# Row loads of the odd heads from Pool's queue, masks ahead of spare work, and the output bias on VectorE

### What does this kernel compute?

```python
x = x + attention(layernorm(x))       # q, k, v projections; softmax(q k^T / 4) v with the band masked out; output projection, bias
x = x + tanh(((layernorm(x) @ weight) @ aux1) @ aux2 + bias)
```

### Which lines change?

The loads for the odd heads of a pair (`e` = 1) move from SyncE to Pool, with semaphores of their own, and TensorE waits for both. VectorE does the masks ahead of the spare work, one unit earlier, adds the output bias itself at four units, and makes both high parts of the second turned chunk ahead of both low parts. Some semaphores are merged, a warm-up beside unit 1 goes, and two places of the tail change their order.

```diff
-WARM_AFTER, WARM_BEFORE_SCORES, WARM_BESIDE = 4, 4, {0: 4, 1: 2}
+WARM_AFTER, WARM_BEFORE_SCORES, WARM_BESIDE = 4, 4, {0: 4}
-    (("turn", 1, 0), (2,) * 4),
-    (("turn", 1, 1), (2,) * 4),
+    (("turn", 1, 0), (1,) * 4),
+    (("turn", 1, 1), (1,) * 4),
 RSQRT_BEHIND = {1: 2, 3: 3}
+FIRST_RANGES_AT = 5
+ADD_BIAS_AT = {43: (0, 0), 44: (0, 1), 66: (1, 0), 67: (1, 1)}
+def masked_at(u):
+    return weighed_at(u) - 2 if lag(u) > 2 else weighed_at(u) - 1
...
         def fast_sync(sp):
-                for e in range(2):
-                    for r in range(len(parts_of)):
-                        ...
-                        sp.dma_start(rows_of[rows, hg * PAIRS:(hg + 1) * PAIRS, tokens][:, pairs], src[:, pairs]
-                                     ).then_inc(rows_in[n % ROWS_IN], 16)
+                for r in range(len(parts_of)):
+                    dst, src = row_block(n, 0, r)
+                    sp.dma_start(dst, src).then_inc(rows_in[n % ROWS_IN], 16)
...
         def fast_pool(pool):
+            def spread_second(n):
+                if n >= 2:
+                    pool.wait_ge(second_rows_in[n % 2], n // 2 * 3 * 16)
+                pool.wait_ge(parts_out[n % 2], (n // 2 + 1) * 16)
+                for r in range(len(FAST_Q)):
+                    dst, src = row_block(n, 1, r)
+                    pool.dma_start(dst, src).then_inc(second_rows_in[n % 2], 16)
...
-            def add_bias(c):
-                ...
             bound_of(0)
+            spread_second(Q)
             rsqrt(1)
-            pool.wait_ge(low_done, QK_FIRST + 1)
+            spread_second(K)
...
             for n in range(len(QK_ORDER)):
                 ...
+                if n >= QK_FIRST:
+                    spread_second(n)
                 if n in RSQRT_BEHIND:
                     rsqrt(RSQRT_BEHIND[n])
...
-                if n == guard_numbers[1] + 1:
-                    for c in range(QCHUNKS):
-                        add_bias(c)
...
         def fast_vector(dve):
+            def add_bias(c, pair):
+                ...
+                dve.tensor_tensor(tiles, tiles, keep["bias_o"][:].unsqueeze(1).to_broadcast([P, 2, EMB]), ALU.add
+                                  ).then_inc(biased, 1)
...
             for u in range(UNITS):
                 ... evacuate
+                for v in range(UNITS):
+                    if masked_at(v) == u and MASKS[v + 1] > MASKS[v]:
+                        mask(v)
                 ... take_spare, scale_pass
-                for v in range(UNITS):
-                    if weighed_at(v) - 1 == u and MASKS[v + 1] > MASKS[v]:
-                        mask(v)
+                if u == FIRST_RANGES_AT:
+                    for n in range(QK_FIRST):
+                        take_range(n)
                 if u == SPLIT_REST_AT:
                     ...
+                if u in ADD_BIAS_AT:
+                    add_bias(*ADD_BIAS_AT[u])
...
             def wait_for_rows(n):
-                pe.wait_ge(rows_in[n % ROWS_IN], (n // ROWS_IN + 1) * 6 * 16)
+                pe.wait_ge(rows_in[n % ROWS_IN], (n // ROWS_IN + 1) * 3 * 16)
+                pe.wait_ge(second_rows_in[n % 2], (n // 2 + 1) * 3 * 16)
```

More of the change, by code:

```diff
@@ L162 @@
 SPLIT_REST_AT = 7
+FIRST_RANGES_AT = 5
+RANGE_ORDER = [QK_FIRST, 0, 1, *range(QK_FIRST + 1, len(QK_ORDER))]
+ADD_BIAS_AT = {43: (0, 0), 44: (0, 1), 66: (1, 0), 67: (1, 1)}
 F_STATS_AT, F_NORMALISE_AT, TAIL_JOIN_AT, WORST_AT = 114, 116, 118, 123
@@ L442, in fast @@
         bias_qk_in = sem("bias_qk_in")
-        bias_v_in = sem("bias_v_in")
-        first_half_in = sem("first_half_in")
+        small_in = sem("small_in")
         ffn_in = sem("ffn_in")
@@ L450, in fast @@
         consts = sem("consts")
-        warm_ready = sem("warm_ready")
         ramp_ready = sem("ramp_ready")
@@ L491, in fast @@
         rows_in = [sem(f"rows_in{i}") for i in range(ROWS_IN)]
+        second_rows_in = [sem(f"second_rows_in{i}") for i in range(2)]
         first_norms_ready = sem("first_norms_ready")
@@ L509, in fast @@
         spare_emptied = sem("spare_emptied")
+        turn_high = sem("turn_high")
         context_done = sem("context_done")
@@ L544, in fast, with row_block @@
         guard_numbers = [QK_ORDER.index((which, 0, 1)) for which in (Q, K)]
+        def row_block(n, e, r):
+            which, c, hg = QK_ORDER[n]
+            tokens = slice(c * CHUNK, (c + 1) * CHUNK)
+            stash, rows_of, parts_of = ((q_parts, qs, FAST_Q), (k_parts, ks, FAST_K))[which]
+            pairs = slice(SLOTS if n < QK_FIRST else 0, PAIRS)
+            rows = slice(e * HALF_P + r * HD, e * HALF_P + (r + 1) * HD)
+            src = stash[hg, :, parts_of[r], tokens].rearrange("(u e d) t -> e d u t", e=2, d=HD)[e]
+            return rows_of[rows, hg * PAIRS:(hg + 1) * PAIRS, tokens][:, pairs], src[:, pairs]
         def fast_sync(sp):
@@ L552, in spread_parts @@
                 if n >= ROWS_IN:
-                    sp.wait_ge(rows_in[n % ROWS_IN], n // ROWS_IN * 6 * 16)
+                    sp.wait_ge(rows_in[n % ROWS_IN], n // ROWS_IN * 3 * 16)
                 sp.wait_ge(low_done, n + 1)
@@ L557, in spread_parts @@
                 sp.wait_ge(parts_out[n % 2], (n // 2 + 1) * 16)
-                pairs = slice(SLOTS if n < QK_FIRST else 0, PAIRS)
-                for e in range(2):
-                    for r in range(len(parts_of)):
-                        rows = slice(e * HALF_P + r * HD, e * HALF_P + (r + 1) * HD)
-                        src = stash[hg, :, parts_of[r], tokens].rearrange("(u e d) t -> e d u t", e=2, d=HD)[e]
-                        sp.dma_start(rows_of[rows, hg * PAIRS:(hg + 1) * PAIRS, tokens][:, pairs], src[:, pairs]
-                                     ).then_inc(rows_in[n % ROWS_IN], 16)
+                for r in range(len(parts_of)):
+                    dst, src = row_block(n, 0, r)
+                    sp.dma_start(dst, src).then_inc(rows_in[n % ROWS_IN], 16)
             def spread_guard(hg):
@@ L592, in fast_sync @@
             sp.dma_start(w_qkv[:, :, 2 * P:V_AT], w_view[:, :, 2 * P:V_AT]).then_inc(w_rest_in, 16)
-            sp.dma_start(bias_v[:], b_v.partition_broadcast(P)).then_inc(bias_v_in, 16)
-            sp.dma_start(keep["first_half"][:], first_half.partition_broadcast(P)).then_inc(first_half_in, 16)
+            sp.dma_start(bias_v[:], b_v.partition_broadcast(P)).then_inc(small_in, 16)
+            sp.dma_start(keep["first_half"][:], first_half.partition_broadcast(P)).then_inc(small_in, 16)
             for c in range(2, CHUNKS):
@@ L648, in bound_of @@
                 pool.tensor_tensor(bound[:], product_max[:], half_power[:], ALU.pow).then_inc(bound_ready, 1)
-            def add_bias(c):
[L652 to L657, removed]
+            pool.memset(warm, 1.0).then_inc(consts, 1)
             pool.memset(keep["minus_half"][:], -0.5).then_inc(consts, 1)
@@ L674, in fast_pool @@
             pool.memset(ones[:], 1.0).then_inc(pool_set, 1)
-            pool.wait_ge(consts, 2)
+            pool.wait_ge(consts, 3)
             pool.wait_ge(powers_ready, 1)
@@ L678, in fast_pool @@
             bound_of(0)
+            spread_second(Q)
             rsqrt(1)
-            pool.wait_ge(low_done, QK_FIRST + 1)
+            spread_second(K)
             pool.wait_ge(pool_set, POOL_SET["allowed"])
-            pool.wait_ge(first_half_in, 16)
+            pool.wait_ge(small_in, 2 * 16)
             pool.tensor_scalar(allowed_edge[:], allowed[:, P:BAND], keep["first_half"][:], None, ALU.max
@@ L776, in take_range @@
                                   apply_absolute_value=True).then_inc(ranged, 1)
+            def add_bias(c, pair):
+                dve.wait_ge(x2_in[c], 16)
+                dve.wait_ge(bias_in, 2 * 16)
+                tiles = x2[c][:, 2 * pair:2 * pair + 2]
+                dve.tensor_tensor(tiles, tiles, keep["bias_o"][:].unsqueeze(1).to_broadcast([P, 2, EMB]), ALU.add
+                                  ).then_inc(biased, 1)
             def multiply_maxima(hg):
@@ L821, in take_spare @@
                         high, low = (xt[:, work[1], part, :, tokens] for part in (HIGH, LOW))
-                        settled(dve.tensor_scalar(high, both, SCALE_UP, None, ALU.mult))
+                        dve.tensor_scalar(high, both, SCALE_UP, None, ALU.mult).then_inc(turn_high, 1)
+                        if work == ("turn", 1, 0):
+                            return
+                        if work == ("turn", 1, 1):
+                            dve.wait_ge(turn_high, 1)
+                            dve.scalar_tensor_tensor(
+                                out=xt[:, 1, LOW, :, 0:2 * P], in0=banks[:, SPARE_BANK[number - 1]].rearrange("p (k i) -> p k i", k=HALVES),
+                                scalar=SCALE_UP, in1=xt[:, 1, HIGH, :, 0:2 * P], op0=ALU.mult, op1=ALU.subtract
+                            ).then_inc(spare_emptied, 1)
+                        dve.wait_ge(turn_high, 2 * work[1] + pair - 1)
```

(22 more changed lines are left out.)

### What does the profiler show before the change?

How to read it: one execution, slowest core, us unless ns; L and a number is a source line. 1 busy time by engine, 2 the same in 40 slices (tenths; PEclk the granted TensorE clock), 3 DMA queues, 4 the chain that set the end, 5 groups by cost and what they waited for, 6 DMA issues and landing times.

```text
span 315.7 us, 5331 instructions; the slowest of 8 cores (311.9 to 315.7 us)
## 1 busy us (share of the span) xinstructions
PE 288.7 (91%) x2051; PEld 87.3 (28%) x2051; DVE 166.6 (53%) x359; ACT 258.5 (82%) x292; POOL 25.3 (8%) x73
## 2 busy tenths in 40 slices
PE   8787779989999989999599899999999999999972
PEld 8553112212133311321112232212222122232641
DVE  6885767555534131479837762251059704652381
ACT  3587476989999998999679799999999999988321
POOL 6020002010000010132000000000000001000060
PEclk9998798999999999999889999999999999999998
DMA  4662215202035002210213100002000000000004
GB/s 108 150 183 71 74 45 140 79 0 83 2 68 151 2 0 84 54 32 3 84 34 91 43 2 0 2 0 86 1 0 2 0 2 0 2 0 2 0 0 141
DMA packets 15702, 14.39 MB, mean 46 GB/s; under 512 B 2020, under 2 KB 15664, under 8 KB 15672
## 3 DMA queue, kind: packets, MB, share of 16 engines
q1 hardware_dynamic: 15256, 13.73, 15.9%
q10 hardware_dynamic: 416, 0.26, 0.3%
HBM read 9.70 MB, written 4.19 MB: 44 GB/s over the span
## 4 chain that ended last, share of the span: by engine, by line
PE 73%; ACT 10%; DVE 5%; issue 5%; DMA 4%; POOL 1%; SPq 0%; DVEq 0%; ACTq 0%
PE banks L1346 34%; PE banks L1322 18%; ACT probs L1218 9%; PE banks L1382 6%; PE banks L1396 4%; PE banks L1418 2%; DMA w_qkv<-in_w_qkv_t 2%; DMA xin<-in_x 2%; PE banks L1411 2%; PE banks L1373 1%; PE banks L1424 1%; PE banks L1525 1%; PE banks L1478 1%; PE banks L1249 1%; PE banks L1484 1%
## 5 line engine op out<-in xcount | busy, mean ns | idle before, releaser
L1218 ACT ACTIVATE probs<-banks 128x1024 f32<-128x1024 f32 x256 | 242.7, 1040 | 28.9 <-PE banks L1322 26.4
L1346 PE MATMUL banks<-probs,vs 128*32 128x512 f32 x1024 | 138.1, 614 | 6.6 <-DVE probs L886 4.5
L1322 PE MATMUL banks<-qs,ks 49*128 49x512 f16 x512 | 81.6, 388 | 1.8 <-DVE ks L803 0.3
L1346 PEld LDWEIGHTS banks<-probs,vs 128*32 128x32 f32 x1024 | 20.7, 108 | 60.3 <-ACT probs L1218 34.5
L1322 PEld LDWEIGHTS banks<-qs,ks 49*128 49x128 f16 x512 | 16.2, 94 | 66.2 <-ACT probs L1218 39.3
L831 DVE TENSOR_SCALAR qk_f<-banks,bias_qk 128x512 f32<-128x512 f32 x10 | 7.5, 751 | 35.0 <-PE banks L1382 34.9
L1382 PE MATMUL banks<-xt,ws 128*128 128x512 f16 x60 | 19.4, 418 | 6.0 <-issue 4.2
L886 DVE TENSOR_TENSOR probs<-probs,allowed 128x576 f32<-128x576 f32 (+2 forms) x36 | 23.4, 678 | 0.5 <-ACT probs L1218 0.2
L847 DVE SCALAR_TENSOR_TENSOR vs<-banks,bias_v 128x128 f32<-128x128 f32 x32 | 7.1, 283 | 25.0 <-PE banks L1396 25.0
L1396 PEld LDWEIGHTS banks<-ws,xt 128*128 128x128 f16 x192 | 11.3, 100 | 20.3 <-issue 17.3
L1396 PE MATMUL banks<-ws,xt 128*128 128x128 f16 x192 | 15.3, 224 | 0.7 <-issue 0.7
(11 more groups left out here) (175 smaller groups left out, 204.5 us busy)
## 6 DMA issues: line engine op xcount, KB each, us to landing
ks<-k_parts SPq DMA_DIRECT2D x42, 64.0 KB, 2.4
xin<-in_x SPq DMA_DIRECT2D x5, 512.0 KB, 7.1
k_parts<-parts SPq DMA_DIRECT2D x8, 256.0 KB, 2.5
qs<-q_parts SPq DMA_DIRECT2D x18, 64.0 KB, 2.4
q_parts<-parts SPq DMA_DIRECT2D x4, 256.0 KB, 2.4
w_qkv<-in_w_qkv_t SPq DMA_DIRECT2D x3, 256.0 KB, 6.7
out<-xin SPq DMA_DIRECT2D x4, 128.0 KB, 2.5
out<-xin SPq DMA_DIRECT2D x1, 512.0 KB, 3.2
```

The costliest lines, as they stand in the source:

```text
L1218: act.activation(probs[:, u % RING, 2 * slot:2 * slot + 2].rearrange("p c q -> p (c q)"), score_banks(2 * u + slot).rearrange("p c q -> p ...
L1322: last = pe.matmul(score_banks(slot)[:, e], ks[rows, pair, kb * P:(kb + 1) * P], qs[rows, pair, qc * CHUNK:(qc + 1) * CHUNK], start=True, ...
L1346: last = pe.matmul(banks[32 * c:32 * c + 32, out_bank(g)], vs[:, kb, at:at + 2 * HD], probs[:, u % RING, c], start=begin, stop=end)
```

### What were the times without the change?

| what | value |
|---|---|
| median of 3 runs | 316.5 us (316.47 to 317.2) |
| profiled execution | 317.53 us |
| its span, slowest core | 315.7 us |
| TensorE matmuls busy | 288.7 us (91%) |
| ScalarE busy | 258.5 us (82%) |
| VectorE busy | 166.6 us (53%) |
| Pool busy | 25.3 us (8%) |
| granted TensorE clock, 20 to 30 / 30 to 40 / 40 to 50 us | 0.99 / 0.67 / 0.84 |

### Did it help?

The kernel now needs 0.59% more time.

| | before | changed |
|---|---|---|
| median of 18 runs each | 316.55 us | 318.44 us |
| ratio, 95% interval | | 1.0059 (1.0040 to 1.0079) |
| span of the profiled execution, slowest core | 315.7 us | 317.4 us |
| ScalarE's exponentials idle before, for TensorE's scores | 26.4 us in 41 waits, longest 3.7 | 30.8 us in 43 waits, longest 14.2 |

The change costs 0.6%. The table of TensorE's waits in the changed kernel has one large row, 14.4 us ahead of a single score.

What follows compares the result with a forecast made beforehand. ScalarE's exponentials and TensorE's scores and products set the pace, so time changes where TensorE waits: 316.5 + 6.5 (late score 9) - 4 (bias addition, mask waits, clock) = 319 us, between 313.5 and 323.5.

Steps and rivals of the forecast that it cites:

- The chain up to Pool's issue: Ahead of unit 8: statistics about 45 us, done by 46.7, root near 48, three issues at 0.5 to 1 us.
- The landing, some 2 us: Ahead of unit 8, Pool's three loads of the second key chunk's rows take some 2 us to land.
- The score of unit 9 some 6.5 us later: At the second key chunk, score 9 starts near 54.5 us, about 6.5 us later than before.
- The bias addition on Pool, 3 us, and 1 us more behind it: In the middle, moving Pool's bias addition to VectorE wins 3 us; later mask waits and low clock another 1 us.
- What the masks bring: Earlier masks and turns may bring chunk 2's statistics to about 45 us; later mask waits share in another 1 us.
- The tail, nothing: At the kernel's end, the reordering was taken as worth nothing.
- The strongest way to the other side: Early statistics, quick Pool issues: score 9 only 2 us late, middle wins 4 to 5, 314 us; chance of faster 0.24.

### Why was the prediction right, and which of its terms were off?

The forecast was 319.0 us and slower; the measured median is 318.44 us. Direction and place of the loss were foreseen. That the number came within 1 us is luck: two terms of the sum were too small by about the same amount. The main cause of the measured outcome is the one that the forecast named: TensorE waits 14.4 us ahead of unit 8, the first unit of the attention that uses the second key chunk, because Pool, which now loads the odd heads' rows of that chunk, has the reciprocal root of chunk 2 ahead of those loads in its program. With the loads put one place ahead of that root, and nothing else altered, the kernel took 304.14 us, 14.3 us less than the changed kernel and 4% less than the kernel before. The Trainium skill states the rule behind it on the page "PSUM — Partial Sum Buffer", section "Engine vs sequencer instructions": the queues of ScalarE, VectorE and GpSimdE are strictly first in, first out. The trace agrees: Pool's loads, ready to go when SyncE issued its half at 36.55 us, left at 47.69, right behind the root.

Times in the list are those of core 6, the slowest in both profiled executions, where nothing else is said.

- **The chain up to Pool's issue.** The forecast put VectorE's statistics of chunk 2, for which Pool's root waits, near 45 us and done by 46.7, the root's end near 48, and the three issues behind it at 0.5 to 1 us each. Measured: statistics from 44.00, aggregated by 45.8, root done at 47.72, issues at 0.58 us each. The order of the steps was right, and on core 6 the times too. But core 6 and core 2 had a stretch of half clock ahead of it (granted clock 0.50 from 28 to 32 us) that the other six did not have; on those the statistics began at 39.0 to 40.0 us, 5 to 6 us ahead of the forecast.
- **The landing, some 2 us.** This term was too small: 5.2 us. SyncE had just issued 1.25 MB of other loads. With those held back until Pool's rows were in, the rows landed after 2.7 us. The forecast gave no row for its 2 us; SyncE's own loads of this size took 2.4 us at the median in the kernel before. What else SyncE would send at that moment was not asked.
- **The score of unit 9 some 6.5 us later.** Measured 10.5 us (58.59 against 48.08). Some 3 us of the 4 us more are the landing; the rest is that TensorE, after the wait, ran at half clock: eight products took 1.93 us at 55.98 and 1.06 at 59.12, with a granted clock of 0.50 from 55 to 57 us and 1.00 from 59 to 61.
- **The bias addition on Pool, 3 us, and 1 us more behind it.** The mechanism was right. Moved to VectorE alone, the addition's going brought the VectorE operation from 3.47 to 0.49 us, the wait from 3.25 to 0.24 us, and the time to 313.58 us, 3.0 us less. The Trainium skill ("SBUF — State Buffer", section "SBUF: two separate sides") says that VectorE and GpSimd share one port pair by an exclusive lock that is held for a whole instruction, and that a VectorE operation takes part in it in a two-port mode or, against a GpSimd operation that reads SBUF, with two inputs in SBUF. The trace does not show an operation's mode, but its times agree: the VectorE operation that began during Pool's 4.70 us of additions ended at 144.70, 0.3 us after Pool. The forecast also had the four additions on VectorE fall where it has slack; where the two at units 66 and 67 lie, between the exponentials of units 64 and 70, every core lost 0.6 us, with the addition moved alone as in the changed kernel, and none with the masks moved alone.
- **What the masks bring.** The forecast counted them only as an earlier arrival of the statistics and within the last microsecond of the middle. With the masks' place alone changed the kernel took 312.39 us, 4.2 us less.
- **The tail, nothing.** It gained 1.5 us (23.5 to 22.0 us behind the last exponential's start). A VectorE operation that took 1.77 us beside Pool's 2.35 us addition takes 0.17 us when it comes ahead of it; that this makes the 1.5 us is likely and not shown, since TensorE's order in the tail changed too.

So the sum came out within 1 us because the loss up to unit 9 was 10.5 us instead of 6.5, and the gain behind it 8.8 us (10.5 less the 1.7 by which the span grew) instead of 4. Where the 8.8 us lie is read from the starts of ScalarE's exponentials, changed kernel less kernel before: 10.3 us late at unit 9, 9.4 at unit 40, 7.9 at units 50 and 60, 3.3 at 64, 4.0 at 70, 2.5 at 80, 3.2 at 127, and 1.7 at the end. The bias addition's place, between units 60 and 64, gives 4.6 us; the gains of 1.5 us each between units 40 and 50 and between 70 and 80 are those that the masks alone gave in the same places (1.6 and 1.5). Core by core the balance differs: in the profiled executions core 2 became 2.8 us longer and core 7 0.5 us shorter, and the metric takes the slowest.

The two moves run alone (3.0 and 4.2 us) do not add up to the 12.5 us that the changed kernel gains over the one before once Pool's order is mended. Of the other 5 us, the tail gives 1.2 to 1.7 by core. Nearly all of the rest lies ahead of unit 40 and differs much from core to core; how it divides among the earlier turns, the high parts and the clock was not tried.

The strongest way to the other side was an early arrival of VectorE at the statistics with quick issues by Pool, so that the score of unit 9 would be only 2 us late. Its conditions happened, on six cores by more than was thought (statistics from 39.0 to 40.0 us, 0.58 us each issue), and its result did not: on those cores the exponentials of unit 9 began 7.0 to 10.1 us later than before. Even there Pool issued its loads 9.5 to 10.0 us after SyncE's half, behind the root, and they took 4.0 to 6.7 us to land.

### What carries over to other kernels?

Before a transfer is moved to another engine's queue, read that engine's whole program as a list in order, and ask of each entry ahead of the transfer what it waits for: an entry that costs two microseconds itself can hold the queue for eleven, as the root did here. Then ask what the old queue will send in its place: beside 1.25 MB of it the moved loads took 5.2 us to land, without it 2.7. A change made of several moves is measured move by move: here one misplaced line hid a gain of 4%.

### What did the runs show of the hardware that was not expected?

- Pool's issue of a 64 KB load took 0.5 to 0.6 us, near SyncE's 0.4. On the eight cores of the changed kernel its loads of key rows landed after 3.0 to 3.4 us at the median where SyncE's took 2.3 to 2.5. The Trainium skill ("DMA: Bandwidth & Descriptors", section "Specifications") has about 1 us to the first byte for the GpSimd path and about 0.6 for SyncE's. The trace agrees in direction: Pool's landed 0.5 to 1.1 us later by core, and 0.1 to 0.7 us later with Pool's order mended.
- With 1.25 MB of other loads issued from 2.5 us earlier on, the same three loads took 5.2 us at the median on core 6 and 6.4 on core 4; with those held back, 2.7 and 2.6.
- After the long wait the clock was still at half with TensorE at work again: 0.50 from 55 to 57 us and 0.71 from 57 to 59, with TensorE busy throughout. These are core 6 of the changed kernel by windows (stretch, length, busy us of PE, PEld, DVE, ACT and POOL, granted clock, DMA share, GB/s):

```profile
40.00:50.00 10.00, 0.66 (x8) 0.00 (x0) 7.69 (x20) 1.42 (x2) 4.03 (x7) 0.73 0.48 140
50.00:60.00 10.00, 4.99 (x33) 1.27 (x33) 0.00 (x0) 2.92 (x4) 0.93 (x2) 0.59 0.34 79
...
55.00:57.00 2.00, 1.99 (x12) 0.35 (x12) 0.00 (x0) 1.34 (x2) 0.00 (x0) 0.50 0.00 0
57.00:59.00 2.00, 2.00 (x21) 0.75 (x13) 0.00 (x0) 0.60 (x1) 0.00 (x0) 0.71 0.03 8
59.00:61.00 2.00, 2.00 (x23) 0.78 (x21) 0.00 (x0) 1.94 (x2) 0.00 (x0) 1.00 0.01 4
```

- A small VectorE operation can be slow beside a long Pool one: 1.77 us for a 128 x 5 tile that alone takes 0.17. Not every one is held up. Beside the same Pool addition a VectorE operation that reads TensorE's banks took 0.54 us, as long as the like one ahead of it, and beside Pool's bias additions two shuffles took 0.79 us each, against 0.73 to 0.79 elsewhere.
